# The last column of a feature matrix goes wholly to VectorE, five to six tiles behind its roundings

## The edit

TensorE makes no product for the last column any more: its narrow products, their weights' set-up on VectorE and the drain go. VectorE adds all 80 tiles. It does so behind its roundings: five tiles behind from tile 5 on, six tiles behind from slot 12 on, and the last six additions come after the second small layer of phase 0. The sum of phase 0 moves from slot 20 to the first addition of phase 1. ScalarE rounds slots 12, 28 and 32 besides the odd ones and 24. VectorE rounds slot 38 before that step's additions, no longer after. The third chunk of weights is loaded one tile earlier.

```diff
-ACT_CAST = {s for s in range(FIRST, SLOTS) if s % 2 == 1} | {24}
-PE_PAIRS = {4: (0, 2), 15: (12,)}
-PE_PSQ = {s + h for firsts in PE_PAIRS.values() for s in firsts for h in range(2)}
+ACT_CAST = {s for s in range(FIRST, SLOTS) if s % 2 == 1} | {12, 24, 28, 32}
+PSQ_LAG = 5
+LAG_GROWS = 12
...
# load_slot(s), before a place is loaded anew
-                    if old in PE_PSQ:
-                        sp.wait_ge(psq_taken, pairs_until(old))
-                    else:
-                        sp.wait_ge(psq_added, KS * psq_before(old + 1))
+                    sp.wait_ge(psq_added, KS * (old + 1))
...
             load_first(6)
+            load_weights(2)
             load_first(7)
-            load_weights(2)
...
+            def add_psq_tile(t):
+                s, kk = t // KS, t % KS
+                wait_landed(dve, s)
+                if t == KT:
+                    dve.wait_ge(side_landed, 16)
+                    dve.wait_ge(psq_added, KT)
+                    dve.wait_ge(psq_bias_ready, 1)
+                    dve_psq_sum(dve, 0, 0)
+                    dve.wait_ge(psq_ready[0], 1)
+                acc, weight = psq_acc[:, kk], con[:, C_WP + t % KT:C_WP + t % KT + 1]
+                if t >= KS:
+                    dve.wait_ge(psq_added, t - KS + 1)
+                if s % PER == 0:
+                    done = nc.vector.tensor_scalar(acc, x_raw[:, s % RING, kk], weight, None, ALU.mult)
+                else:
+                    done = nc.vector.scalar_tensor_tensor(acc, x_raw[:, s % RING, kk], weight, acc,
+                                                          ALU.mult, ALU.add)
+                done.then_inc(psq_added, 1)
...
# VectorE, tiles of the first slots
-                if t == 3 * KS:
-                    set_up_psq()
-            wait_landed(dve, FIRST - 1)
-            add_psq(FIRST - 1)
+                if t == PSQ_LAG:
+                    dve.wait_ge(con_landed, 16)
+                    nc.vector.tensor_scalar(psq_bias[:, :], con[:, C_BP:C_BP + 1], 2.0, None,
+                                            ALU.mult).then_inc(psq_bias_ready, 1)
+                if t >= PSQ_LAG:
+                    add_psq_tile(t - PSQ_LAG)
...
# VectorE, every later slot
-                if s == DVE_DRAIN:
-                    dve.wait_ge(psq_taken, PAIRS)
-                    dve.wait_ge(psq_added, KS * psq_before(s) - 1)
-                    dve_drain(dve, 0, psq_drained)
-                    dve.wait_ge(psq_drained, 1)
...
-                if s < PSQ_FIRST and s not in ACT_CAST:
+                if s not in ACT_CAST:
                     cast_slot(s)
...
-                if s not in PE_PSQ:
-                    wait_landed(dve, s)
-                    add_psq(s)
-                if s >= PSQ_FIRST and s not in ACT_CAST:
-                    cast_slot(s)
+                for t in range(KS * s - PSQ_LAG - (s > LAG_GROWS), KS * (s + 1) - PSQ_LAG - (s >= LAG_GROWS)):
+                    add_psq_tile(t)
...
             dve_hidden2(dve, 0)
+            for t in range(KT * PHASES - PSQ_LAG - 1, KT * PHASES):
+                add_psq_tile(t)
...
# TensorE
-                if s in PE_PAIRS:
-                    pe.wait_ge(psq_w_ready, 1)
-                    for first in PE_PAIRS[s]:
-                        psq_products(first)
...
-                if s == PER:
-                    pe.wait_ge(psq_drained, 1)
```

More of the change, by code:

```diff
@@ L44 @@
 W_RING = 2
-PSQ_M = 32
 WARM = 15
@@ L54 @@
 FIRST_CASTS = [t + BLKS for t in range(FIRST * KS)]
-ACT_CAST = {s for s in range(FIRST, SLOTS) if s % 2 == 1} | {24}
-PE_PAIRS = {4: (0, 2), 15: (12,)}
-PE_PSQ = {s + h for firsts in PE_PAIRS.values() for s in firsts for h in range(2)}
+ACT_CAST = {s for s in range(FIRST, SLOTS) if s % 2 == 1} | {12, 24, 28, 32}
+PSQ_LAG = 5
+LAG_GROWS = 12
 SPREAD = 3
 BODY = SLOTS - SPREAD
-DVE_DRAIN = 18
 ACT_BLACK = (23, 24)
@@ L72 @@
 DVE_HIDDEN = 29
-PSQ_FIRST = 38
 PE_LAYERS = 25
@@ L95, in casts_before @@
     return sum((other in ACT_CAST) == scalar for other in range(FIRST, s))
[L98 to L109, removed]
 RUNS = 3
-PAIRS = pairs_until(SLOTS)
 def build(nc, slab, x, w, consts, stm, out):
@@ L134, in build @@
         con = sb("con", [P, C_ALL], F32)
-        psq_w = sb("psq_w", [P, KT, PSQ_M], BF16)
-        psq_rest = sb("psq_rest", [P, 2, KT], F32)
         psq_bias = sb("psq_bias", [P, 1], F32)
@@ L187, in build @@
         warm_set = sem("warm_set")
-        psq_w_zeroed = sem("psq_w_zeroed")
-        setup_step = sem("setup_step")
-        psq_w_ready = sem("psq_w_ready")
         psq_bias_ready = sem("psq_bias_ready")
@@ L199, in build @@
         low_checked = sem("low_checked")
-        psq_taken = sem("psq_taken")
         psq_added = sem("psq_added")
-        psq_drained = sem("psq_drained")
         g_drained = sem("g_drained")
@@ L431, in _ @@
                 wait_cast(sp, SLOTS - 2)
-                sp.wait_ge(psq_taken, PAIRS)
-                sp.wait_ge(psq_added, KS * psq_before(SLOTS))
+                sp.wait_ge(psq_added, KS * SLOTS)
                 sp.wait_ge(lo_ready, NCH)
@@ L453, in _ @@
             nc.gpsimd.memset(pick[:, HID + QUARTERS - 1:HID + QUARTERS], 1.0).then_inc(ones_set, 1)
-            nc.gpsimd.memset(psq_w[:, :, :], 0.0).then_inc(psq_w_zeroed, 1)
         @block.scalar
@@ L551, in first_lo_part @@
                                                ALU.subtract)
[L553 to L569, removed]
             def cast_first(t, cols):
@@ L619, in _ @@
                         dve_mix(dve, 0, m, 0, BLKS, 0, m)
-                if s == PER:
-                    dve.wait_ge(psq_ready[0], 1)
-                if s not in PE_PSQ:
-                    wait_landed(dve, s)
-                    add_psq(s)
-                if s >= PSQ_FIRST and s not in ACT_CAST:
-                    cast_slot(s)
+                for t in range(KS * s - PSQ_LAG - (s > LAG_GROWS), KS * (s + 1) - PSQ_LAG - (s >= LAG_GROWS)):
+                    add_psq_tile(t)
             dve.wait_ge(flag_sum_ready, 1)
@@ L633, in _ @@
             with dve.If(general == 1):
-                dve.wait_ge(psq_added, KS * psq_before(SLOTS))
+                dve.wait_ge(psq_added, KS * SLOTS)
                 dve.wait_ge(end_set_done, MT)
@@ L680, in main_product @@
                                         skip_group_check=(s >= PER and b == 1))
[L682 to L693, removed]
             def pe_general(pe):
```

## What the kernel has to compute

```python
wp = wfts @ ft_w.T + ft_b            # (1024, 257), 5120 features
bp = bfts @ ft_w.T + ft_b
w, wpsqt = (wp[:, :256], wp[:, 256:])
b, bpsqt = (bp[:, :256], bp[:, 256:])
acc = stm * concat([w, b]) + (1 - stm) * concat([b, w])
x = crelu(acc)                       # clip to 0..1
x = crelu(x @ l1_w.T + l1_b)         # 512 -> 32
x = crelu(x @ l2_w.T + l2_b)         # 32 -> 32
x = x @ l3_w.T + l3_b                # 32 -> 1
return x + (wpsqt + bpsqt) * (stm - 0.5)
```

## The kernel as it stood

| | |
|---|---|
| median of three runs | 167.25 us (167.03 to 167.67) |
| the profiled execution, its own time | 166.88 us |
| its span in the trace | 165.1 us |
| TensorE busy | 159.2 us (96%) |
| VectorE busy | 141.2 us (86%) |
| ScalarE busy | 122.6 us (74%) |
| moved by DMA | 48.12 MB, mean 291 GB/s |
| granted TensorE clock | 0.998 of full speed |

### One profiled run, no edit

How to read it: one execution, slowest core, us unless ns; L and a number is a source line. 1 busy time by engine, 2 the same in 40 slices (tenths; PEclk the granted TensorE clock), 3 DMA queues, 4 the chain that set the end, 5 groups by cost and what they waited for, 6 DMA issues and landing times.

```text
span 165.1 us, 2093 instructions
## 1 busy us (share of the span) xinstructions
PE 159.2 (96%) x791; PEld 125.9 (76%) x791; DVE 141.2 (86%) x159; ACT 122.6 (74%) x79; POOL 2.2 (1%) x10
## 2 busy tenths in 40 slices
PE   6799999999999999999999999999999999999993
PEld 2386868888888886888888887888888888787871
DVE  0347697999995599999999999999999999977782
ACT  3148398999889999989999999969785996402110
POOL 5000000000000000000000000000000000000000
PEclk9999999999999999999999999999999999999999
DMA  4999999999999997999999663999888900000000
GB/s 131 299 408 411 410 417 416 427 408 404 427 423 419 415 419 244 387 423 421 415 425 421 272 248 83 413 324 345 359 324 326 385 2 0 2 0 4 4 1 1
DMA packets 8251, 48.12 MB, mean 291 GB/s; under 512 B 936, under 2 KB 1072, under 8 KB 3760
## 3 DMA queue, kind: packets, MB, share of 16 engines
q1 hardware_dynamic: 8152, 47.58, 72.6%
q10 hardware_dynamic: 88, 0.40, 1.0%
HBM read 47.97 MB, written 0.00 MB: 291 GB/s over the span
## 4 chain that ended last, share of the span: by engine, by line
PE 90%; DMA 5%; SPq 2%; DVE 1%; issue 0%
PE bank L676 86%; DMA raw<-x 5%; PE bank L353 2%; PE bank L690 1%; SPq L403 1%; PE bank L362 0%; PE bank L337 0%; DVE x_cast L575 0%; SPq L380 0%; SPq L389 0%; SPq L407 0%; PE bank L344 0%; PE bank L369 0%; PE bank L340 0%; PE bank L373 0%
## 5 line engine op out<-in xcount | busy, mean ns | idle before, releaser
L676 PE MATMUL bank<-x_cast,w_hi 128*128 128x512 f32 x320 | 100.7, 392 | 1.6 <-DVE x_cast L575 1.4
L676 PE MATMUL bank<-x_cast,w_lo 128*128 128x512 f32 x320 | 99.9, 389 | 0.0
L543 DVE SCALAR_TENSOR_TENSOR psq_acc<-raw,con,psq_acc 128x1024 f32<-128x1024 f32 x64 | 78.2, 1277 | 0.2 <-DMA raw<-x 0.2
L469 ACT ACTIVATE low_bits<-raw 128x4096 uint8<-128x4096 uint16 x20 | 72.3, 3616 | 2.0 <-DMA raw<-x 1.8
L676 PEld LDWEIGHTS bank<-x_cast,w_hi 128*128 128x128 f32 x320 | 59.6, 188 | 16.3 <-issue 2.0
L676 PEld LDWEIGHTS bank<-x_cast,w_lo 128*128 128x128 f32 x320 | 60.1, 188 | 12.6
L476 ACT CAST x_cast<-raw 128x2048 fp32r<-128x2048 f32 x19 | 36.3, 1910 | 9.5 <-PE bank L676 7.0
L531 DVE CAST x_cast<-raw 128x2048 fp32r<-128x2048 f32 x16 | 19.5, 1220 | 0.2 <-DMA raw<-x 0.2
L523 DVE TENSOR_TENSOR w_lo<-raw,w_hi 128x1024 fp32r<-128x1024 f32 x9 | 11.0, 1220 | 5.6 <-ACT w_hi L460 5.6
L575 DVE CAST x_cast<-raw 128x1024 fp32r<-128x1024 f32 (+1 forms) x11 | 6.9, 642 | 10.0 <-DMA raw<-slab 6.7
L460 ACT CAST w_hi<-raw 128x1024 fp32r<-128x1024 f32 x9 | 9.4, 1049 | 5.7 <-DMA raw<-w 5.7
(11 more groups left out here) (52 smaller groups left out, 30.4 us busy)
## 6 DMA issues: line engine op xcount, KB each, us to landing
raw<-x SPq DMA_DIRECT2D x35, 1024.0 KB, 7.5
raw<-x SPq DMA_DIRECT2D x9, 512.0 KB, 10.4
raw<-w SPq DMA_DIRECT2D x9, 512.0 KB, 9.5
side<-stm SPq DMA_DIRECT2D x1, 512.0 KB, 11.5
raw<-slab SPq DMA_DIRECT2D x1, 384.0 KB, 4.1
raw<-slab ACTq DMA_DIRECT2D x1, 384.0 KB, 5.9
raw<-w SPq DMA_DIRECT2D x1, 256.0 KB, 6.5
con<-consts SPq DMA_DIRECT2D x1, 249.0 KB, 9.8
```

The costliest lines, as they stand in the source:

```text
L469: nc.scalar.activation(low_bits[:, :, :], words.rearrange("p k (n h) -> p k n h", h=2)[:, :, :, 0], ACT.Copy, accum_out=low_sums[:, pair:p ...
L543: done = nc.vector.scalar_tensor_tensor(acc, x_raw[:, s % RING, kk], weight, acc, ALU.mult, ALU.add)
L676: return nc.tensor.matmul(bank[:, acc_bank(s // PER, m, b), :], (w_hi, w_lo)[part][:, tile_place(k), m * P:(m + 1) * P], x_cast[:, s % CAS ...
```

## Measured

The edit cost 6.9% of the run time.

The changed kernel takes 179.28 us (median of four runs, 178.28 to 181.26), the kernel before 167.14 us beside it: a ratio of 1.0692, 95% interval 1.0651 to 1.0734, so about 12 us more. The ratio leaves out the execution of 181.26 us, a slow one, over 1.5% above the shortest. The profiled execution, the shortest of the four, took 178.28 us, with a span of 176.5 us; its rows account for 11.4 us of span.

A forecast was written before the change was run, and what follows sets the result against it. TensorE was taken to bound the kernel before, busy 96% of the span. Closing sums at 156, 2.7 us of sums and 9.2 of mixes end near 168, 7.2 us later: 167.25 + 7.2, about 174.5 us, range 170.0 to 178.0.

The forecast's parts named there:

- TensorE's 1.7 us are lost at slot 12: TensorE at slot 12: dropping 24 narrow products gains about 1.7 us, lost again in a stall for ScalarE's rounding until 54.3.
- VectorE sets the end, with ten additions left behind slot 37: VectorE's queue near the end: ten additions remain after slot 37's where four did, and the last mix ends 7.2 us later.
- the four mixes ran without a gap: VectorE after the closing sums: four mixes follow without a gap and take 9.2 us, ending near 168 instead of 160.76.
- the idle time ahead of 56 us: VectorE early on: idle time before 56 us takes up much of 14.5 us of added additions, less 6 given back.
- Six additions put off cost 7.2 us: VectorE behind the second layer: six of the ten late additions stand there and delay the closing sums by 7.2 us.
- VectorE waits 2 us for the last checks, since ScalarE has three more roundings: VectorE before slot 38: a 2 us wait for ScalarE's last checks, pushed back by three more roundings; closing sums at 156.

## Afterwards

### Why the prediction was right in direction and wrong in size and in one cause

The main cause of the 12 us is the lag: VectorE's additions come five to six tiles behind its roundings (a slot is two tiles, and a ring of six places holds the loaded slots). With the number of additions and all other work unchanged, but the lag given up at slot 13, the kernel took 170.02 us instead of 179.28, some 9 of the 12 us; this also moves the sum of phase 0 back ahead of that phase's mixes, which was not run apart. The lag costs twice. It leaves six additions, 7.26 us, behind VectorE's wait for the last of the low-bit checks that ScalarE makes of each pair of slots; moving just these ahead of the wait gave 173.31 us. And it frees places in the ring late, so that the checks come late and the wait is long.

**TensorE's 1.7 us are lost at slot 12.** The forecast was that TensorE gains 1.7 us without its narrow products and stalls as long at slot 12, so that it stands where it was. The stall was right: ScalarE reached that rounding behind its check at 52.70 us, and TensorE stood still for 1.73 us. (Three slots of 3.6 us counted back from 63.67 us, where the narrow products ahead of slot 15 began before, give 52.9 us for slot 12, not the 52.6 of the forecast, and so a stall of 1.4 us.) But TensorE did not stand where it was: it began slot 15's main products at 65.71 us, before at 64.23, as part of what the narrow products of slots 0 to 3 had cost (1.04 us) was already lost in waits of 0.63 and 0.16 us for VectorE's roundings at 23 and 31 us. The three roundings alone, in the kernel before, cost 1.1 us (168.56 against 167.48). TensorE then did not set the end; its further waits, 1.52 us for slot 27 and 1.75 us for the sum of the checks, were not forecast.

**VectorE sets the end, with ten additions left behind slot 37.** Right: the four mixes ran without a gap, in 8.8 us against 9.2 forecast, and the last ended 11.4 us later than before. That the idle time ahead of 56 us takes up much of the added work held too: VectorE began slot 20's rounding at 78.53 us with six additions and the sum of phase 0 (2.7 us) still owed, before at 80.57 us with both done.

**Six additions put off cost 7.2 us.** Right in size: they took 7.26 us, from 153.41 us on.

**VectorE waits 2 us for the last checks, since ScalarE has three more roundings.** This is the step that failed, in size and in cause. The wait was 6.28 us, and the closing sums began at 160.70 us and not at 156. Of these 4.7 us the wait makes 4.3; VectorE also came to it 1.4 us later than before, and a gap of 0.9 us ahead of the closing sums fell away. The forecast end, 174.5 us, plus 4.7 and less the 0.4 us of the mixes, is 178.8 us; the profiled execution took 178.28 us and the median was 179.28, above the range that ended at 178.0 us. The roundings were not what made the wait: with them undone in the changed kernel, VectorE still waited 6.28 us and the time was 179.06 us. What made it was a circle. VectorE adds slot 21 only at 99 to 101.6 us, behind two mixes; slot 27 can be loaded only then, and ScalarE, which had been ready, waits 6.05 us for it. At the end the same again: the load of slot 39 waits for slot 33's additions, six tiles behind, goes out at 138.25 us and lands at 143 us, ScalarE checks it until 146.6 us, and VectorE stands before the sum of the checks while its own put-off additions lie behind that wait. I had priced the lag as work that comes late, and not as places in the ring that come free late.

The rest of the loss, 2.5 us with the lag given up at slot 13, goes with TensorE, whose last set the last mix then waits for again. Its waits at slots 12 and 14 (1.62 and 1.90 us) and at 23 and 31 us for VectorE's roundings (0.60 and 0.29 us) are 4.4 us, against the 1.6 us that its narrow products held it before (1.04 us for sixteen, 0.56 us for eight). That leaves 2.8 us where the spans differ by 3.2; it was not taken apart further.

The busy shares would not have told this. The Trainium skill, Perfetto Trace Analysis, section Identifying the Most-Contended Engine, takes the engine with the highest occupancy, and judges TensorE by the arithmetic it does and by the busy share of its weight loads. By occupancy VectorE leads the weight loads in both profiles, with 86% before and 85% after, against 76% and 72%; yet only after does it set the end. The Trainium skill, same page, section Optimization Strategy, goes on to the gaps and what ended them, and there this trace agrees: the 6.28 us gap leads by ScalarE's last check and slot 39's landing to VectorE's own late additions.

### What to carry to other kernels

Work put off in an engine's queue holds its input buffers for as long, so price it twice: by its own time where it finally stands, and by the loads that wait for its buffers, followed up to the engine that needs these loads. Before an engine waits for another one's last step, look whether that step needs data whose place the waiting engine itself frees late, and put its own pending work ahead of the wait. An early backlog that an engine can afford need not be carried to the end: catching up once in mid-kernel cost 1.90 us of TensorE's time here, and the kernel was some 9 us shorter.

### What the hardware showed unexpectedly

In the profiled execution of the kernel with the six additions moved ahead of the wait, TensorE waited 2.55 us for the sum of the checks and then ran at half clock. TensorE's windows of that execution (stretch, us, busy us and instructions, granted clock, DMA share, GB/s), and rows of its timeline before the wait, at it and behind it:

```profile
143.00:147.00 4.00, 2.46 (x11) 1.00 0.00 0
147.00:149.00 2.00, 0.99 (x11) 0.66 0.00 0
149.00:151.00 2.00, 2.00 (x5) 0.50 0.00 0
151.00:153.00 2.00, 2.00 (x6) 0.50 0.00 0
153.00:155.00 2.00, 2.00 (x7) 0.64 0.00 0
155.00:157.00 2.00, 2.00 (x10) 1.00 0.00 0
```

```profile
144.39 0.62 PE L625 MATMUL bank<-x_cast,w_hi 128*128 128x512 f32 x2
144.85 0.62 PE L625 MATMUL bank<-x_cast,w_lo 128*128 128x512 f32 x2
148.01 0.19 PE L688 MATMUL bank<-ones,low_sum 128*1 128x1 f32 x2 [2.55 <-DVE low_sum L567]
...
148.71 1.22 PE L625 MATMUL bank<-x_cast,w_hi 128*128 128x512 f32 x2
...
150.59 1.05 PE L625 MATMUL bank<-x_cast,w_hi 128*128 128x512 f32 x2
151.44 1.06 PE L625 MATMUL bank<-x_cast,w_lo 128*128 128x512 f32 x2
...
155.16 0.40 PE L625 MATMUL bank<-x_cast,w_hi 128*128 128x512 f32 x1
```

A pair of products took 0.85 us instead of 0.46 while the granted clock was 0.50, the lower of its two levels, 1.2 GHz. The first eight pairs behind the wait, from 148.71 to 155.16 us, took 6.45 us; at 0.453 us a pair, the rate before the wait, they would have taken 3.6. That execution took 175.24 us, the other four of the same kernel 172.96 to 173.75. In the change's own profile a wait of 1.75 us at the same place was followed by a granted clock of 1.00. With ScalarE's three roundings undone the wait there was 1.96 us, and the clock fell too, for a shorter time:

```profile
147.00:149.00 2.00, 2.00 (x8) 0.71 0.00 0
149.00:151.00 2.00, 2.00 (x7) 0.50 0.00 0
```

The Trainium skill, TensorE: Matmul & The Clock Gate, Part 1, says that the throttled state is the default and activity releases it; the rows at 147 to 157 us agree, the clock falling after a wait and coming back under products. So a wait of TensorE can cost more than its own length: here 2.55 us of wait and some 2.8 us of slower products behind it. Where VectorE set the end, as with the roundings undone, those slower products did not lengthen the kernel: its mixes run without a gap. Of each kernel one execution was traced, so how often the clock falls behind such a wait is not shown.
